# The attention's projections of the first 128 columns moved behind its last product, and the third quad's output transposes behind the last quad's last scores

### Which function is being tuned?

```python
# L1, x: (2, 1024, 256), 16 heads of 16
q, k = _rope(_rms(q, lnq_w), _rms(k, lnk_w), pos)
scores = jnp.einsum('bhqd,bhkd->bhqk', q, k) / jnp.sqrt(jnp.float32(Dh))
attn = jax.nn.softmax(scores, axis=-1)
attn_out = jnp.einsum('bhqk,bhkd->bhqd', attn, v)
attn_out = attn_out.transpose(0, 2, 1, 3).reshape(B, T, D)
x = x + gate_msa[:, None, :] * (attn_out @ proj_w + proj_b)
h = _rms(x) * (1.0 + scale_mlp[:, None, :]) + shift_mlp[:, None, :]
mlp = jax.nn.silu(h @ w1_w) * (h @ w3_w) @ w2_w
x = x + gate_mlp[:, None, :] * mlp
```

### Which lines change?

Both `project(j, 0)` leave the loop over the last quad. `project(0, 0)` now stands behind the last value products in the place of `keep_warm(2)`, and `project(1, 0)` in the place of the `keep_warm(2)` between the last transposes and the last projections. The accumulation into bank j = 1 now begins with the `ident` x `x_own` product. The transposes of quad 2's output (`out`, 2) go from t = 4 of quad 3, ahead of its scores, to t = 6, behind the value products of that pair.

```diff
-WARM_TAIL = (2, 3, 2, 10, 4)
+WARM_TAIL = (10, 4)
-OUT_AT = 4
+OUT_AT = (4, 4, 4, 6)
-PROJ_AT = (24, 29)
...
-                    if n > 0 and t == OUT_AT:
+                    if n > 0 and t == OUT_AT[n]:
                         blocks[-1].append(("out", n - 1))
...
-                return mm(proj_bank(j), ..., start=(k == 0), stop=(k == KD - 1), skip_group_check=True)
+                return mm(proj_bank(j), ..., start=(k == 0 and j == 0), stop=(k == KD - 1), skip_group_check=True)
...
-                    parts[at].append(entry)
+                    parts[2 if entry[1:3] == ("out", NQ - 2) else at].append(entry)
...
                     stream(behind)
-                    for j in range(OT):
-                        if PROJ_AT[j] // PAIR == b // PAIR:
-                            pe.wait_ge(w_gated, 2)
-                            pe.wait_ge(bank_used, STREAM_AT["part", 0] + 1)
-                            if j == 1:
-                                pe.wait_ge(bank_used, STREAM_AT["out", NQ - 2] + 1)
-                            project(j, 0)
             for b in range(BLOCKS * NQ - PV_LAG, BLOCKS * NQ):
                 p_v(b)
-            keep_warm(WARM_TAIL[0], BU_BANK)
+            pe.wait_ge(w_gated, 2)
             pe.wait_ge(bank_used, STREAM_LAST)
+            project(0, 0)
             for j in range(OT):
                 pe.wait_ge(pv_copied, NQ + j)
                 nc.tensor.transpose(last_out_bank(j), pv_sb[...], ident[:, :]).then_inc(out_last, 1)
             pe.wait_ge(own_biased, 1)
             for j in range(OT):
-                mm(proj_bank(j), ident[:, :], x_own[:, j, :], start=False, stop=False, skip_group_check=True)
+                mm(proj_bank(j), ident[:, :], x_own[:, j, :], start=(j == 1), stop=False, skip_group_check=True)
             reach(pe, u_ready, KD * GR["att", 0])
             for j in range(OT):
                 pe.wait_ge(last_normed, j + 1)
                 nc.tensor.transpose(last_part_bank(j), attn[...], ident[:, :]).then_inc(part_last, 1)
-            keep_warm(WARM_TAIL[2], BU_BANK)
+            project(1, 0)
             for j in range(OT):
                 pe.wait_ge(u_ready, KD * GR["att", 0] + j + 1)
                 project(j, KD - 1).then_inc(own_out_ready, 1)
-            keep_warm(WARM_TAIL[3], BU_BANK)
+            keep_warm(WARM_TAIL[0], BU_BANK)
```

More of the change, by code:

```diff
@@ L1992, in project @@
             def project(j, k):
-                return mm(proj_bank(j), u_k[0][:, k, j * P:(j + 1) * P], w_proj[:, k, :], start=(k == 0), stop=(k == KD - 1), skip_group_check=True)
+                return mm(proj_bank(j), u_k[0][:, k, j * P:(j + 1) * P], w_proj[:, k, :], start=(k == 0 and j == 0), stop=(k == KD - 1), skip_group_check=True)
             def out_T(bank, n):
@@ L2135, in _ @@
             pe.wait_ge(own_x, OT)
-            keep_warm(WARM_TAIL[4], FF_OUT)
+            keep_warm(WARM_TAIL[1], FF_OUT)
             def gates_and_values(p):
```

### What did one profiled run look like?

The page is one execution under the profiler, slowest core; times in us unless marked ns, Lnnn a source line. Parts: engine busy times, 40 slices in busy tenths (PEclk is TensorE's granted clock), DMA queues, the critical chain, the costliest instruction groups (busy, mean ns, idle before and its releaser), DMA issues.

```text
span 205.6 us, 3780 instructions; the slowest of 8 cores (204.6 to 205.6 us)
## 1 busy us (share of the span) xinstructions
PE 191.4 (93%) x1379; PEld 135.8 (66%) x1379; DVE 153.8 (75%) x366; ACT 118.0 (57%) x198; POOL 74.0 (36%) x112
## 2 busy tenths in 40 slices
PE   8997889799999999999997997989999999999994
PEld 2456678578999699699683745435455455555992
DVE  4989998856888568979897899899999959115121
ACT  7055964348618748734985676245575778856120
POOL 5128101568997757416824644006000000001000
PEclk9999999999999999999999999999999999999999
DMA  4999997100000000064028046860000000000001
GB/s 86 280 312 301 278 316 192 39 0 0 2 5 0 0 3 0 0 116 91 0 42 163 5 80 124 237 187 0 1 3 0 0 3 1 3 0 2 3 0 51
DMA packets 19586, 15.04 MB, mean 73 GB/s; under 512 B 13488, under 2 KB 17008, under 8 KB 19568
## 3 DMA queue, kind: packets, MB, share of 16 engines
q1 hardware_dynamic: 19568, 14.80, 28.2%
HBM read 11.38 MB, written 0.26 MB: 57 GB/s over the span
## 4 chain that ended last, share of the span: by engine, by line
PE 50%; DVE 29%; POOL 6%; ACT 6%; issue 6%; DMA 1%; SPq 0%; DVEq 0%; ACTq 0%; POOLq 0%
PE P L1718 7%; DVE pmax L1253 7%; PE P L2026 6%; PE P L2013 5%; PE P L1971 4%; PE P L1800 4%; PE P L1813 3%; PE P L1785 3%; PE P L1772 3%; PE P L2159 2%; POOL nrm L606 2%; PE P L1708 2%; PE P L1830 2%; DVE s_buf L1166 2%; DVE bn L842 1%
## 5 line engine op out<-in xcount | busy, mean ns | idle before, releaser
L1253 DVE TENSOR_REDUCE pmax<-P 128x1 f32<-128x512 f32 x64 | 40.3, 681 | 3.4 <-PE P L1971 3.2
L1670 ACT ACTIVATE s_buf<-P 128x1024 f32<-128x1024 f32 x32 | 31.0, 1021 | 13.6 <-PE P L2013 13.6
L1718 PE MATMUL P<-zeros_bf 128*128 128x512 bf16 x94 | 26.4, 416 | 1.3 <-DVE zeros_bf L934 1.0
L1971 PE MATMUL P<-work,q_st 96*128 96x512 bf16 x64 | 20.5, 382 | 2.9 <-DVE pmax L1253 1.2
L1813 PE MATMUL P<-w_hi,h_hi 128*128 128x256 f32 x64 | 19.2, 300 | 0.0
L1481 ACT ACTIVATE s_buf<-P,small 128x256 f32<-128x256 f32 x32 | 13.4, 469 | 9.5 <-PE P L1785 5.2
L1718 PEld LDWEIGHTS P<-zeros_bf 128*128 128x128 bf16 x94 | 9.6, 106 | 12.9 <-issue 4.2
L1813 PE MATMUL P<-w_hi,h_lo 128*128 128x256 f32 x64 | 18.1, 283 | 0.0
L1813 PE MATMUL P<-w_lo,h_hi 128*128 128x256 f32 x64 | 18.1, 283 | 0.0
L2026 PE MATMUL P<-s_buf,v_all 128*32 128x256 f32 x256 | 17.1, 385 | 0.2 <-ACT s_buf L1670 0.2
L1489 ACT ACTIVATE h_hi<-s_buf 128x512 fp32r<-128x512 f32 x16 | 9.8, 628 | 12.5 <-PE P L1813 12.3
(11 more groups left out here) (260 smaller groups left out, 428.9 us busy)
## 6 DMA issues: line engine op xcount, KB each, us to landing
v_all<-in_L_cond_W SPq DMA_DIRECT2D x2, 1024.0 KB, 17.5
work<-in_L_cond_adaln_w SPq DMA_DIRECT2D x1, 1536.0 KB, 23.6
s_buf<-in_L_cond_w_w SPq DMA_DIRECT2D x2, 640.0 KB, 7.3
work<-in_L_cond_Wm SPq DMA_DIRECT2D x1, 768.0 KB, 10.2
w_qkv<-in_L_cond_qkv_w SPq DMA_DIRECT2D x1, 768.0 KB, 14.7
s_buf<-in_L_cond_w_w SPq DMA_DIRECT2D x1, 704.0 KB, 4.1
x_tok<-in_x SPq DMA_DIRECT2D x2, 256.0 KB, 5.6
work<-in_L_cond_Wm SPq DMA_DIRECT2D x1, 512.0 KB, 5.7
```

The lines of the kernel that those rows point to most:

```text
L1253: v.tensor_reduce(out=pmax[:, m, hd, t, half:half + 1], in_=bank, axis=AX.X, op=ALU.max).then_inc(bank_used, 1)
L1670: a.activation(probs[:, b % PROBS, :], (P01, P23)[b % 2][:, :], ACT.Exp).then_inc(p_ready, 1)
L1718: mm(bank, zeros_bf[:, :], zeros_bf[:, :].unsqueeze(1).to_broadcast([P, BANK // P, P]), start=True, stop=True)
L1971: return mm(bank, q_st[0:SP_ROWS, h, t * P:(t + 1) * P], k_st[0:SP_ROWS, h, half * BANK:(half + 1) * BANK], start=True, stop=True)
```

### What were the times without the change?

| | before |
|---|---|
| median of 3 runs | 207.31 us |
| the profiled execution, its own time | 207.38 us |
| its span on the slowest core (204.6 to 205.6 over 8 cores) | 205.6 us |
| PE busy | 191.4 us (93%) |
| DVE busy | 153.8 us (75%) |
| ACT busy | 118.0 us (57%) |
| `keep_warm` L1718, 94 matmuls | 26.4 us, 416 ns each |
| exponentials L1670, 32 | 31.0 us, 1021 ns each |
| scores L2013, 128 | 16.7 us, 273 ns each |
| value products L2026, 256 | 17.1 us, 385 ns each |
| granted clock of PE, all 40 slices | 9 or more tenths |

### What was predicted before the run?

The prediction took TensorE to set the end of the last quad's loop, about 0.95 us earlier, with 0.13 us given back in the tail: 0.95 - 0.13 = 0.8, 207.31 - 0.8 = 206.5 us, range 206.1 to 207.1.

### Did it help?

About level: a run takes 0.43% less time than it did.

The changed kernel takes 206.28 us (median of 6 runs, 206.20 to 206.76) against 207.30 us before; the ratio is 0.9957, 95% interval 0.9946 to 0.9967. That is 0.89 us less (0.68 to 1.12), 0.43%. The profiled execution took 206.2 us with a span of 204.4 us on its slowest core, core 4 as before; the granted clock is 0.998 to 1.0 on all cores, as it was. Five executions of the kernels measured further down ran on one or both dies at a lower granted clock and took about 228 us; they count in no median or ratio here.

The account below looks back on a forecast made before the run.

Parts of the forecast that it names:

- The loop would end 0.95 us earlier: Last quad: TensorE, through last, ends its value products at about 181.3 us instead of 182.27, about 0.95 us earlier.
- nearly in step: Last quad: ScalarE and TensorE run almost together, last scores ending near 178.95 us, last exponentials near 180.4, not 181.58.
- ScalarE's idle 1.25 us is the most that can be had: Last quad: ScalarE's waits for scores, 0.38 + 0.30 + 0.57 = 1.25 us, are the upper limit of the gain.
- The transposes' 0.37 us stay on the chain: Behind the last scores TensorE still owes 1.00 us of value products, 0.37 of moved transposes and 1.00 of last products.
- 0.13 us are given back in the tail: Tail: projections cost 0.63 us against 0.54 for warm-ups, and about 0.47 against 0.43 at the second place; 0.13 us lost.
- already lay on the chain: Tail: the warm-ups that the projections replace were taken as part of the chain, at 0.54 and 0.43 us.
- VectorE's division of quad 2 is over in time: Moved to the end of the loop, it takes about 0.5 us and should finish before the last value products.
- The strongest way to be slower: Exponentials pace the quad, so little gain; tail projections cost 0.2 us more each than warm-ups; about 207.7 us; slower: chance 0.05.

### Why was the prediction right: the gain is real, and two small terms missed in opposite directions?

The main cause: in the last quad ScalarE waited for scores, and TensorE made each of the two projections (0.63 us) between one pair's value products and the next pair's scores. With the change ScalarE's idle time there fell from 1.25 to 0.17 us, and the last value products ended 0.81 us sooner after the quad's first scores. With the projections moved alone the kernel took 206.28 us, the time of the whole change, ratio 0.9959 (0.9946 to 0.9971). With three matmuls on zeros put back in the two places, the changed kernel was 0.15% slower than before. In the tail the projections stand where TensorE waits for a copy of ScalarE anyway, and cost nothing: from the end of the last value products to the first addition behind the MLP it is 19.90 us with them, 19.91 before.

Point by point:

- **The loop would end 0.95 us earlier.** Right in kind, too large by 0.14: the distance from the quad's first scores to the last value products fell from 10.62 to 9.81 us, by 0.81. The mis-sized term is the time of the three pairs that end with the last scores: the forecast has these from 172.78 to 178.95 us, 6.17 us or 2.06 a pair, and they took 2.11, 2.11 and 2.08, 6.30 us in all. It let ScalarE run on at 1.94 us a pair "nearly in step" with TensorE, with little for the hand-overs; in fact the six exponentials took 6.15 us from the first start to the last end, 2.05 a pair. The scores of a pair's second block wait for the exponentials two blocks earlier, and eight score matmuls that take 0.88 us when nothing holds them took 1.07 to 1.11. The last scores ended at 179.05 and not at 178.95, with the whole stretch beginning 0.04 earlier. Behind them the sum held to the hundredth: 1.00 + 0.37 + 1.00 = 2.37 us.
- **ScalarE's idle 1.25 us is the most that can be had.** It held: of 0.38 + 0.30 + 0.57 a single 0.17 is left, and the exponentials end 1.09 us earlier. The value products end only 0.85 earlier by the two traces' clocks, because TensorE is the last to be through. ScalarE cannot make a pair faster than its two exponentials, 1.94 us. The Trainium skill, "ScalarE: Activation LUTs", section "What ACT_TABLE_LOAD costs", puts an activation with immediate scale and bias at 186 ns and 0.833 ns an element, with about 93 ns of overlap back to back; an estimate from it is 1.04 us for 1,024 elements and 1.99 for a pair. The trace agrees within 3%: 1.023 us each, 1.94 a pair.
- **The transposes' 0.37 us stay on the chain.** The forecast counted them among what delays the scores and again as work behind them, and the second is what the runs show: moved alone they gave a ratio of 1.0001 (0.9992 to 1.0009), and without their move the projections' move gave the same time, with a loop of 9.71 us rather than 9.81. With the projections gone TensorE waits for exponentials where the transposes stood, so they cost no more there; where they stand now, it has nothing to wait for and they count in full. The forecast didn't say that this half of the change is worth nothing.
- **0.13 us are given back in the tail, since the projections take longer than the warm-ups.** Wrong: nothing was given back. The step that failed is pricing the warm-ups as work that "already lay on the chain", so that whatever is longer in their place is paid in full. Taking both away from the kernel before changed nothing (ratio 1.0002, 0.9993 to 1.0011): under the first lies ScalarE's copy of the last output (0.29 us and 0.14 of hand-over on the chain once it is bare), under the second its copy of the transposed part. A busy engine's filler hides the wait beneath it from the chain. The room is small all the same: with the warm-ups put ahead of the projections the tail took 0.65 us longer.
- **VectorE's division of quad 2 is over in time.** Right: its last piece starts at 180.69 us and takes 0.29, the value products end at 181.42.
- **The strongest way to be slower** was that exponentials pace the quad and that the tail costs 0.2 us more for each projection. The first came in part: TensorE now waits 0.19 to 0.23 us for exponentials in each of three pairs (1.07 to 1.11 us for scores of 0.88), and the loop still ended 0.81 us earlier. The second didn't come. The projection in the tail's first place does take 0.63 us on the chain, where the warm-up took 0.54, but the transposes behind it then take 0.27 instead of 0.36; from the value products to their end it is 0.89 us with the projection, 0.90 with the warm-up and 0.86 with nothing in the place.

In sum 0.81 - 0.00 = 0.8 us, where 0.95 - 0.13 was forecast; that the two misses are of one size and cancel is luck. The difference of medians, 1.02 us, and of the spans, 1.2, is larger than what the chain shows (0.86 at each point of the tail up to the last additions). In this pair of traces the rest of the span lies behind these, mostly in the stores of the output, 2.0 us to landing before and 1.8 after, which the change doesn't touch; by the ratio of all runs the gain is 0.89 us (0.68 to 1.12).

The gain isn't divided in proportion to work moved. One projection moved gave 0.38 us in the trace, the second 0.55 more, 0.93 of the 1.26 us that the two take on TensorE (0.63 each); the rest went into longer waits for exponentials (an estimate from the chains: TensorE's own work fills 10.41 of the loop's 10.62 us before, and 9.15 of 9.71 with both moved).

### What carries over to other kernels?

When one engine feeds another in lockstep, small jobs with no hurry belong neither between its bursts, where they hold the other engine up, nor behind the last of them, but where the same engine waits for a copy, and filler matmuls mark such places. Before filler or a job is priced as part of the chain, take it away in thought and ask which copy or semaphore the next instruction would then wait for; if that one ends at about the same time, the place is free up to that length and no further. A job that leaves the place between two bursts but stays ahead of the loop's own end hasn't left the chain: the transposes of 0.37 us gained nothing by it, and between the bursts, where the engine would have waited for the other one anyway, they cost no more.

### What did the runs show of the hardware that was not expected?

A full-width matmul right behind value products, which go to the array in strips of 32 columns (`128*32` in the trace), costs more than elsewhere: two matmuls on zeros 0.54 us against 0.43, a projection 0.63 against 0.43 behind zeros, and three matmuls on zeros 0.75 against about 0.65 (an estimate from the 2.16 us of ten further on). Ahead of the first such instruction the row of weight loads (`PEld`) stands idle, as in the changed kernel's timeline behind the last value products:

```profile
181.34 0.30 PEld L1993 LDWEIGHTS P<-w_proj,u_k 128*128 128x128 f32 x2 [0.41 <-issue]
181.81 0.31 PEld L2108 LDWEIGHTS P<-ident,pv_sb 128*128 128x128 f32 x2 [0.17 <-ACT pv_sb L1662]
```

The first load begins 0.41 us after the last load of the value products, as if it could not be made beneath matmuls still in flight. It isn't a wait for VectorE's division of quad 2, which ended at 180.98: with the projections moved alone that division was through over 4 us earlier (176.69), and the idle stretch is the same 0.41 us. The Trainium skill, "TensorE: Matmul & The Clock Gate", section "The mechanism", says that loads overlap with matmuls in flight only where the row groups differ. The trace agrees for this step but not everywhere. In the kernel before, the loads of eight scores, on 98 rows, begin at 174.04 us, while the projection's matmul, on all 128 rows, is on the chain until 174.41:

```profile
173.71 0.30 PEld L1994 LDWEIGHTS P<-w_proj,u_k 128*128 128x128 f32 x2 [0.41 <-issue]
174.04 0.97 PEld L2013 LDWEIGHTS P<-q_st,work 98*128 98x128 bf16 x8
```

So the measurement narrows the rule, and no run isolates what holds the load up behind the value products.
